# Two steps side by side in the products and on the diagonal of a CIN kernel

**Profile.** How to read it: one execution, slowest core, us unless ns; L and a number is a source line. 1 busy time by engine, 2 the same in 40 slices (tenths; PEclk the granted TensorE clock), 3 DMA queues, 4 the chain that set the end, 5 groups by cost and what they waited for, 6 DMA issues and landing times.

```text
span 162.3 us, 3831 instructions
## 1 busy us (share of the span) xinstructions
PE 131.0 (81%) x1598; PEld 115.0 (71%) x1598; DVE 94.6 (58%) x214; ACT 93.1 (57%) x168; POOL 93.9 (58%) x92
## 2 busy tenths in 40 slices
PE   0089995910299897994999998999999779999993
PEld 0056653600299776993999998799989679998992
DVE  0788349999999299999945953692597000000000
ACT  3126740599745537799334699736389974462031
POOL 6777777787787877877787777778760000000000
PEclk9999997895579999999599999999999999999999
DMA  4995557811000411000101231001041000013000
GB/s 102 324 177 163 113 103 174 200 29 14 8 12 18 99 32 18 12 10 11 19 11 16 48 77 23 13 16 16 12 85 32 8 4 0 4 31 68 14 0 1
DMA packets 10168, 8.60 MB, mean 53 GB/s; under 512 B 3165, under 2 KB 8967, under 8 KB 10152
## 3 DMA queue, kind: packets, MB, share of 16 engines
q1 hardware_dynamic: 7464, 6.99, 15.9%
q0 software_dynamic: 2688, 1.38, 7.3%
HBM read 6.59 MB, written 0.00 MB: 41 GB/s over the span
## 4 chain that ended last, share of the span: by engine, by line
PE 50%; ACT 20%; SPq 11%; DMA 7%; DVE 5%; issue 4%
PE bank L347 16%; PE bank L331 10%; ACT diag L513 8%; DMA ids_row<-in_ids_of 6%; ACT diag L523 6%; SPq L239 5%; PE bank L296 4%; PE bank L368 4%; PE bank L416 4%; SPq L257 3%; PE bank L309 3%; PE bank L392 2%; PE bank L394 2%; PE bank L393 2%; ACT v_or_prod L507 1%
## 5 line engine op out<-in xcount | busy, mean ns | idle before, releaser
L276 POOL DMA_INDIRECT emb<-in_tbl,idx x84 | 92.3, 1099 | 26.1 <-issue 25.3
L309 PE MATMUL bank<-w_pairs,sums 128*128 128x352 f32 x52 | 18.7, 524 | 8.7 <-DMA sums<-in_w_t 8.7
L368 PE MATMUL bank<-sums,wgt 128*128 128x128 f32 x208 | 24.3, 277 | 1.1 <-ACT wgt L563 0.8
L368 PEld LDWEIGHTS bank<-sums,wgt 128*128 128x128 f32 x208 | 23.5, 192 | 2.2 <-ACT sums L462 1.2
L347 PE MATMUL bank<-diag,prod 128*64 128x108 f32 x256 | 15.4, 275 | 10.7 <-ACT diag L523 10.7
L462 ACT ACTIVATE sums<-bank 128x432 f32<-128x432 f32 x32 | 17.0, 532 | 11.9 <-PE bank L347 11.7
L309 PEld LDWEIGHTS bank<-w_pairs,sums 128*128 128x128 f32 x52 | 11.5, 224 | 15.5 <-issue 11.4
L347 PEld LDWEIGHTS bank<-diag,prod 128*64 128x64 f32 x256 | 13.4, 148 | 11.9 <-issue 11.7
L536 ACT ACTIVATE v_or_prod<-bank 128x352 f32<-128x352 f32 x26 | 12.0, 463 | 16.4 <-PE bank L309 13.9
L768 DVE TENSOR_SCALAR h_sb<-bank,cols_sb 128x128 f32<-128x128 f32 x1 | 0.3, 350 | 32.9 <-PE bank L424 32.9
L513 ACT ACTIVATE diag<-emb_t 32x512 f32<-32x512 f32 x16 | 18.6, 1164 | 0.1
(11 more groups left out here) (86 smaller groups left out, 187.6 us busy)
## 6 DMA issues: line engine op xcount, KB each, us to landing
sums<-in_w_t SPq DMA_DIRECT2D x2, 832.0 KB, 6.7
emb<-in_tbl,idx POOLq DMA_INDIRECT x84, 3.0
sums<-sums_raw SPq DMA_DIRECT2D x8, 160.0 KB
ids_row<-in_ids_of SPq DMA_DIRECT2D x4, 312.5 KB
wt<-in_W_top SPq DMA_DIRECT2D x2, 512.0 KB, 7.6
gram<-sums_raw SPq DMA_DIRECT2D x40, 8.0 KB
table_sb<-in_tbl SPq DMA_DIRECT2D x3, 125.0 KB
w_sb<-in_w SPq DMA_DIRECT2D x1, 338.0 KB, 3.2
```

The source lines that it names most:

```text
L276: nc.gpsimd.indirect_dma_start(out=emb[:, q, f * K:(f + 1) * K], out_offset=None, in_=tables[ORDER[f]], in_offset=bass.IndirectOffsetOnAxi ...
L309: nc.tensor.matmul(bank[l % 4][:, 0:NCOL], w2_sb[:, ORDER[l], :], w1_pairs[:], start=True, stop=True).then_inc(v_filled, 1)
L368: nc.tensor.matmul(z2_bank[:, 0:P], wgt1[:, l, :], sums1[:, l, :], start=(l == 0), stop=False)
```

**Old kernel.**

| | before |
|---|---|
| time, median of 3 runs (lowest to highest) | 165.89 us (164.99 to 167.16) |
| the profiled execution: its time, its span | 163.82 us, 162.3 us |
| PE, PEld busy | 131.0, 115.0 us |
| DVE, ACT, POOL busy | 94.6, 93.1, 93.9 us |
| chain that ended last: PE, ACT, SPq, DMA, DVE | 50%, 20%, 11%, 7%, 5% |

**Reference program.**

```python
e = stack([tbl_f[ids[:, f]] for f in range(26)], axis=1)         # (512, 26, 32): batch, field, k
x1 = einsum('bik,bjk,hij->bhk', e, e, W1) + b1[None, :, None]    # h = 128
x2 = einsum('bik,bjk,hij->bhk', x1, e, W2) + b2[None, :, None]
z = concat([x1, x2], axis=1).sum(-1).reshape(512, -1)            # 256 columns
h = relu(concat([z, dense_ctx], axis=1) @ W_top1 + b_top1)       # 272 -> 512
h = relu(h @ W_top2 + b_top2)                                    # 512 -> 256
y = h @ W_top3
```

**Patch.** The steps stand in pairs. In `prods` and `diag` the innermost index is now the parity of the step, so words of two neighbouring steps are adjacent, and TensorE reads weights and moving columns with a stride of two words. ScalarE lays each of the three groups of fields by itself (the first two were laid together); VectorE multiplies one field, or one distance of fields, per instruction (before, two at a time in places). The waits are the same.

```diff
-        diag = sb("diag", [P, 2, SQ, F + 1, NG])
+        diag = sb("diag", [P, 2, SQ // 2, F + 1, NG, 2])
...
+            def weights(q, t, col, n):
+                return at(prods[q % 2], (t - t % 2) * NP + 2 * col + t % 2, (2, n))
             def moving(q, t, l0):
-                return diag[:, q % 2, t, l0:].rearrange("p l g -> p (l g)")
+                return diag[:, q % 2, t // 2, l0:, :, t % 2].rearrange("p l g -> p (l g)")
...
-  ... sum1_banks[n % 3][r:r + HC, o:o + W1], at(prods[q % 2], t * NP + r, (1, HC)),
+  ... sum1_banks[n % 3][r:r + HC, o:o + W1], weights(q, t, r, HC),
...
+            def lay(q, c):
+                n, l0 = N_OF[c], (U0, V0, A0)[c]
+                def fields(rows):
+                    return emb_t[rows, q % 2, SLOT[c]:SLOT[c] + n].rearrange("p f (t b) -> p f t b", b=2)
+                def columns(o):
+                    return at(prods[q % 2], 2 * o, (2, n), (2 * NP, SQ // 2), (1, 2))
+                if c < 2:
+                    nc.scalar.activation(columns(RAW + l0), fields(slice(0, P)), ACT.Copy)
+                nc.scalar.activation(columns(LIST1[c]), fields(slice(0, P)), ACT.Square)
+                for g in range(NG):
+                    rows = slice(g * SQ, (g + 1) * SQ)
+                    last = nc.scalar.activation(diag[rows, q % 2, :, l0:l0 + n, g].rearrange("p t f b -> p f t b"),
+                                                fields(rows), ACT.Copy)
+                return last
...
             def lay_first(q):
...
-                nc.scalar.activation(at(pd, RAW, (NU, 2), (1, NU), (NP, SQ)), both, ACT.Copy)
-                nc.scalar.activation(at(pd, LIST1[0], (LIST1[1], 2), (1, NU), (NP, SQ)), both, ACT.Square)
-                for g in range(NG):
-                    rows = slice(g * SQ, (g + 1) * SQ)
-                    dst = diag[rows, q % 2, :, U0:U0 + NUV, g].rearrange("p t (c f) -> p t c f", c=2)
-                    src = emb_t[rows, q % 2, SLOT[0]:SLOT[0] + 2 * SLOT[1]].rearrange("p (c s) t -> p t c s", c=2)
-                    last = nc.scalar.activation(dst, src[:, :, :, 0:NU], ACT.Copy)
-                last.then_inc(first_diag_ready, 1)
+                lay(q, 0)
+                lay(q, 1).then_inc(first_diag_ready, 1)
             def lay_last(q):
...
+                lay(q, 2).then_inc(last_diag_ready, 1)
...
-            def square(q, c, d0, nd, n, parts=1):
...
+            def square(q, c, d, n):
+                et = emb_t[:, q % 2]
+                return nc.vector.tensor_tensor(
+                    at(prods[q % 2], 2 * (LIST1[c] + d * N_OF[c]), (2, n), (2 * NP, SQ // 2), (1, 2)),
+                    at(et, SLOT[c] * SQ, (SQ, n), (2, SQ // 2), (1, 2)),
+                    at(et, (SLOT[c] + d) * SQ, (SQ, n), (2, SQ // 2), (1, 2)), ALU.mult)
...
-                for u in range(0, NU, 2):
-                    nc.vector.tensor_tensor(at(pd, UV + u * NV, (NV, 2), (1, NV), (NP, SQ)),
-                                            at(et, u * SQ, (SQ, 2), (0, NV), (1, SQ)),
-                                            at(et, SLOT[1] * SQ, (0, 2), (SQ, NV), (1, SQ)), ALU.mult)
+                for u in range(NU):
+                    nc.vector.tensor_tensor(at(pd, 2 * (UV + u * NV), (2, NV), (2 * NP, SQ // 2), (1, 2)),
+                                            at(et, u * SQ, (0, NV), (2, SQ // 2), (1, 2)),
+                                            at(et, SLOT[1] * SQ, (SQ, NV), (2, SQ // 2), (1, 2)), ALU.mult)
```

More of the change, by code:

```diff
@@ L330, in list_two @@
                     for r, col in ((0, UV), (HC, NP - HC)):
-                        mm = nc.tensor.matmul(sum2_banks[n % 2][r:r + HC, o:o + W2], at(prods[q % 2], t * NP + col, (1, HC)),
+                        mm = nc.tensor.matmul(sum2_banks[n % 2][r:r + HC, o:o + W2], weights(q, t, col, HC),
                                               moving(q, t, A0), start=True, stop=True)
@@ L346, in list_one @@
                     for r in (0, HC):
-                        mm = nc.tensor.matmul(sum1_banks[n % 3][r:r + HC, o:o + W1], at(prods[q % 2], t * NP + r, (1, HC)),
+                        mm = nc.tensor.matmul(sum1_banks[n % 3][r:r + HC, o:o + W1], weights(q, t, r, HC),
                                               moving(q, t, 0), start=True, stop=True)
@@ L504, in lay_first @@
                     act.wait_ge(cleared, q + 1)
-                et, pd = emb_t[:, q % 2], prods[q % 2]
-                both = at(et, 0, (SLOT[1] * SQ, 2), (SQ, NU), (1, SQ))
-                nc.scalar.activation(at(pd, RAW, (NU, 2), (1, NU), (NP, SQ)), both, ACT.Copy)
-                nc.scalar.activation(at(pd, LIST1[0], (LIST1[1], 2), (1, NU), (NP, SQ)), both, ACT.Square)
-                for g in range(NG):
-                    rows = slice(g * SQ, (g + 1) * SQ)
-                    dst = diag[rows, q % 2, :, U0:U0 + NUV, g].rearrange("p t (c f) -> p t c f", c=2)
-                    src = emb_t[rows, q % 2, SLOT[0]:SLOT[0] + 2 * SLOT[1]].rearrange("p (c s) t -> p t c s", c=2)
-                    last = nc.scalar.activation(dst, src[:, :, :, 0:NU], ACT.Copy)
-                last.then_inc(first_diag_ready, 1)
+                lay(q, 0)
+                lay(q, 1).then_inc(first_diag_ready, 1)
             def lay_last(q):
                 act.wait_ge(emb_turned, 3 * q + 3)
[L519 to L525, removed]
+                lay(q, 2).then_inc(last_diag_ready, 1)
             act.wait_ge(w1_in, 16)
@@ L603, in _ @@
                 nc.vector.memset(diag[:, i], 0.0).then_inc(cleared, 1)
-            nc.vector.memset(at(prods[0], ONES, (NP, SQ), (1, 1)), 1.0)
+            nc.vector.memset(at(prods[0], 2 * ONES, (2 * NP, SQ // 2), (1, 2)), 1.0)
             dve.wait_ge(cleared, 2)
             for g in range(NG):
-                nc.vector.memset(diag[g * SQ:(g + 1) * SQ, :, :, F, g], 1.0)
+                for i in range(2):
+                    nc.vector.memset(diag[g * SQ:(g + 1) * SQ, i, :, F, g], 1.0)
             def marks_of(q):
@@ L682, in first_group @@
                     dve.wait_ge(sum1_filled, (q - 1) * T1)
-                square(q, 0, 1, 1, NU)
-                square(q, 0, 2, 2, NU)
+                for d in range(1, NU // 2):
+                    square(q, 0, d, NU)
             def second_group(q):
@@ L691, in second_group @@
                 et, pd = emb_t[:, q % 2], prods[q % 2]
-                for u in range(0, NU, 2):
-                    nc.vector.tensor_tensor(at(pd, UV + u * NV, (NV, 2), (1, NV), (NP, SQ)),
-                                            at(et, u * SQ, (SQ, 2), (0, NV), (1, SQ)),
-                                            at(et, SLOT[1] * SQ, (0, 2), (SQ, NV), (1, SQ)), ALU.mult)
-                square(q, 1, 1, 1, NU)
-                square(q, 1, 2, 2, NU)
-                square(q, 0, NU // 2, 1, NU // 2, parts=2)
+                for u in range(NU):
+                    nc.vector.tensor_tensor(at(pd, 2 * (UV + u * NV), (2, NV), (2 * NP, SQ // 2), (1, 2)),
+                                            at(et, u * SQ, (0, NV), (2, SQ // 2), (1, 2)),
+                                            at(et, SLOT[1] * SQ, (SQ, NV), (2, SQ // 2), (1, 2)), ALU.mult)
+                for d in range(1, NU // 2):
+                    square(q, 1, d, NU)
+                for c in range(2):
+                    square(q, c, NU // 2, NU // 2)
             def last_group(q):
@@ L706, in last_group @@
                 for d in range(1, NA2 // 2):
-                    square(q, 2, d, 1, NA2)
-                square(q, 2, NA2 // 2, 1, NA2 // 2).then_inc(one_ready, 1)
+                    square(q, 2, d, NA2)
+                square(q, 2, NA2 // 2, NA2 // 2).then_inc(one_ready, 1)
             def add(dst, term):
@@ L757, in _ @@
             dve.wait_ge(turned_filled, len(turns))
-            nc.vector.memset(at(prods[1], ONES, (NP, SQ), (1, 1)), 1.0)
+            nc.vector.memset(at(prods[1], 2 * ONES, (2 * NP, SQ // 2), (1, 2)), 1.0)
             for q in range(1, NQ):
```

**After the run.** Change in run time: -5.1%.

| | before | after |
|---|---|---|
| time, median (lowest to highest) | 165.44 us (164.23 to 167.16, 4 runs) | 157.69 us (155.41 to 160.37, 4 runs) |
| ratio, 95% interval | | 0.949 (0.941 to 0.958) |
| the profiled execution: its time, its span | 163.82, 162.3 us | 155.41, 153.9 us |
| PE, PEld busy | 131.0, 115.0 us | 129.5, 114.5 us |
| DVE, ACT, POOL busy | 94.6, 93.1, 93.9 us | 87.1, 83.1, 87.5 us |

The kernel is 5.1% faster. First the page after: the chain by line, and the groups that answer to those shown of before and to the earlier trace rows.

A forecast was written before the change was run, and what follows sets the result against it. The prediction took the path through TensorE, waiting for ScalarE's lays, as the bound: first quarter -3.4, second -2.0, third 0, the fourth held by gathers, so 165.9 - 5.4 = 160.5 us, 8 in 10 between 157.8 and 163.8.

The forecast's parts named there:

- the last quarter's: Last quarter: gathers paced by GpSimd, not by this work; TensorE starts near 125.6 instead of 131.00, 5.4 us earlier.
- Words in pairs run at nearly the adjacent rate: ScalarE and VectorE writes: pairs run nearly as fast as adjacent words; 0.3 to 0.45 us per 256-element ScalarE instruction.
- The lays would shrink from 10.2 to 6.8 us: ScalarE's lays per quarter: 17 instructions at 0.4 us, 6.8 us for the 10.2 held now, 3.4 less.
- the first quarter: First quarter: 3.4 us saved by the shorter lays, of the 10.7 us that TensorE starts its lists late.
- The second quarter: Second quarter: 2.0 us saved, all that TensorE waited there for the diagonal.
- a chance: After the second quarter's wait: a larger gain if TensorE's low clock goes away too; no size given.
- the sum: Whole path: first quarter -3.4, second -2.0, third 0; last lists 5.4 us earlier, so 165.9 - 5.4 = 160.5 us.
- The third quarter: Third quarter: TensorE waits for the moves of the Gram rows instead, so 0 us gained.
- The way to the other side: TensorE's lists, about 41 us: reading every second word slows them a quarter, adding 10 us, 171 us; slower by over 2%: 0.11.

**Why the time fell further than predicted.**

The main cause is shown: ScalarE and VectorE write two adjacent words at a time instead of scattered single ones. With the same cut of the work and single words the kernel took 167.04 us beside 164.13 before, 2.0% slower; with the words in pairs it is 5.1% faster. The lays (ScalarE's copies of the fields into the products and onto the diagonal) stand between VectorE's turns and TensorE's lists, and TensorE's waits for them fell from 14.3 us in three quarters to 8.3 us in one. The diagonal alone in pairs gave 3.7%, the products alone, with VectorE's shorter instructions, 2.0%.

The step of the prediction that failed is the last quarter's. It held the gathers' pace fixed, so that TensorE could start the last lists at 125.6 at the earliest; the gathers sped up with the change, and it started at 122.06.

Point by point, what the prediction said and what the runs showed:

- Words in pairs run at nearly the adjacent rate: right. A VectorE product went from 723 to 488 ns for 320 elements. Between 256 and 320 elements that is (488 - 423) / 64 = 1.0 ns per element, where it had been (1031 - 706) / 192 = 1.7 between 320 and 512. The Trainium skill states this in "Vector Engine (DVE) Microarchitecture Reference", section 5.2, "Measured stream behaviour on trn2": a port keeps its full rate when its elements come in runs of at least two adjacent words on an 8-byte boundary, 1.05 ns per column against 1.71 for a destination that hops 4 KiB at every element. The trace agrees.
- The lays would shrink from 10.2 to 6.8 us: too much by one microsecond. They took 7.8 us from the first lay to the last (31.31 to 39.10). The mis-sized term is the price of one instruction: 0.40 us was estimated, and the diagonal's copies on 32 partitions start 0.48 apart with 256 elements and 0.56 with 320, while the products' lays on 128 partitions start 0.30 apart. So the first quarter gave 2.4 us, not 3.4, and its lists took 0.6 us longer.
- The second quarter would give the 2.0 us that TensorE waited: right (2.1). But there the wait had also lowered its clock. Before, the lists after a wait of 2.1 us began at a granted clock of 0.61, most of the stretch at 1.2 GHz; after the change, and in both kernels with one half of it (waits of 0.9 and 1.0 us), they began at 1.00, 2.4 GHz. That gave another 1.3 us of the whole: 4.0 us for the first 64 matmul records became 2.7. The prediction named this only as a chance and left it out of the sum. The Trainium skill, "TensorE: Matmul & The Clock Gate", section "HAM oscillation — how this bites in real kernels", describes waits for data that throttle the array so that the next stretch starts cold; in this quarter the trace agrees. In the last quarter it is not so plain: the lists began at 1.00 after a wait of 1.49 us before the change, and at 0.57 after one of 1.6 us with only the products in pairs.
- The third quarter would give nothing before its lists: right. The Gram moves (a DMA of the quarter's sums, for which TensorE waits) still hold it, 14.1 us both times. Up to here the path after the first lay had shrunk by 5.1 us where the prediction had 5.4. That this is so near is luck: 3.4 forecast for the first quarter against 1.8 measured with its lists, and 2.0 for the second against 3.3 with its lists and clock.
- The fourth would be held by gathers "paced by GpSimd, not by this work", with TensorE starting at 125.6: this step failed. The gathers' pace depended on the changed work: VectorE's last turn (its transposes of the last gathered group) moved from 122.68 to 116.62, since VectorE's products of 512 single words (1.03 us) had stretched the gathers beside them. All kernels in which the products take 0.72 us or less have gathers of 85.7 to 87.7 us in all, the two with those of 1.03 us 92.2 or 92.3. Cutting only VectorE's long products in two, with the diagonal in pairs, brought them from 92.2 to 87.7 us. In the kernel with only the diagonal in pairs the old pace stayed, and there TensorE did start at 125.92, as the sum had it; it could have started 1 us earlier, which was too little to be measured (159.24 us with the shorter instructions, 157.93 without). In the whole change TensorE is free earlier, so there the same pace would have cost more: 125.6 - 122.06 = 3.5 us of the profiled execution, an estimate, as no run has the whole change with slow gathers. The Trainium skill, "SBUF — State Buffer", section "Who interferes with whom", says that a VectorE instruction with two inputs in SBUF contends with GpSimd's reads, and the products have two such inputs. The traces agree in that the gathers stretch beside these products, by 0.5 us and more when they are long. That the shared interface is the reason, no run here shows.
- The way to the other side, TensorE slowed by reading every second word: it exists, and is small. The lists cost 0.5 to 0.6 us more in each quarter that can be compared at one clock, some 2.2 us over all four (an estimate from these), about 4% of their time where this counter-case had a quarter. With adjacent words for TensorE they are back at 15.55 us in the last quarter.

The last quarter's step accounts for the gap by itself. Laid on the profiled execution of before, the sum gives a span of 162.3 - 5.4 = 156.9 us; 3.5 us off by the earlier start of the last lists, and 0.5 on by their stride, make the 153.9 measured. Whatever else came earlier than forecast could reach the end only because the gathers no longer held the last quarter.

One part of it may not be the change's. Between the two profiled executions 2.0 us arise before the first lay, most of it because TensorE's clock was 0.79 between 24 and 32 us before and 1.00 after (its last 14 matmuls of the first stage took 5.13 us against 4.16). Of the eight profiled executions in this study (before, after and six variants) two had such a dip: the one of before, and one of a variant that started its first lay at 35.39. From the first lay to the end the change is worth 129.0 - 122.6 = 6.4 us by the traces. How often the kernel before has the dip is open: without these 2.0 us its profiled execution would have taken 161.8, and the fastest of its 19 other runs took 163.0.

**What to carry to other kernels.**

Where an engine scatters 4-byte words, make the innermost index one that the reader can afford to step over, and write two adjacent words at a time: here it took 31 to 33% off instructions of 320 elements, and cost the reader, TensorE with fp32 operands, 4% of its lists. Before holding one engine's rate constant in a forecast, check whether the engine that is being changed runs beside it. And price a wait in front of TensorE at its length plus what the clock may then cost: here 1.3 us after 2.1 us of waiting, 1.6 us after one wait of 1.6, and nothing after another of 1.49.

**What the runs showed of the hardware that was not expected.**

- GpSimd's indirect gathers, 0.94 us each undisturbed, lasted up to 1.65 us beside VectorE products of 1.03 us. With products of 0.72 us and less, single words or pairs made little difference (86.2 to 87.7 against 85.7 to 87.6 us for all 84). Beside 65 short additions in a row single gathers still took up to 3.50 us.
- TensorE pays for a stride of two fp32 words on either operand: 0.81 us instead of 0.76 for 16 records of 108 moving columns when the moving operand is strided, 0.94 us instead of 0.91 for 32 records of 44 columns when the weights are.
- ScalarE's copies onto 32 partitions of the diagonal start 0.48 us apart for 256 elements, its copies on 128 partitions, which go to the products, 0.30 us apart for the same number; with single words 0.67 and 0.43. Whether the partitions or the destination make the difference, no run here shows.
